# Weight splits on GpSimd: pieces of 256 columns for whole operations, and output weights loaded ahead of a wait

## The chip, the cores and the metric

The kernel runs on the 8 cores of one Trainium2 chip. Four sequences are computed by two cores each; the cores exchange nothing. The metric is the device time in microseconds (us) of one execution, set by the slowest core.

## The reference, cut to what matters

The input is 4 sequences of 512 tokens of width 512, all in float32. Six residual layers follow one another: a routed low-rank layer, an attention, the same low-rank layer again, a dense layer with a mixture of four low-rank experts, a second attention, the dense layer again.

```
x = x + 0.5 * L0_ffn(layernorm(x))      # top-1 of 8 experts of rank 16
x = x + L0_attn(layernorm(x))           # 32 heads of 16, one shared K and V
x = x + 0.5 * L0_ffn(layernorm(x))
x = x + 0.5 * L1_ffn(layernorm(x))      # x @ W_base.T + b, and 4 experts of rank 8
x = x + L1_attn(layernorm(x))           # 32 heads of 16, own K and V, biases
x = x + 0.5 * L1_ffn(layernorm(x))
```

Both attentions are causal, with a bias that falls linearly with distance (a slope for each head). The products with large weights are `x @ Wq`, `x @ Wkv`, `o @ Wo` (first attention), `x @ W_base.T`, `x @ w_qkv.T` and `o @ w_out.T`.

## The kernel before, in words

**Split weights.** A float32 product is made of products of high and low parts. Each weight `w` is kept as a rounded high part `h` (type fp32r) and a low part `l = w - h`. The making of the two parts is called a split: a cast, then a subtraction that reads the weight and the cast. The query and key weights of the first attention are split at the start by ScalarE and VectorE. All others are split by GpSimd: first the output weights of the first attention (raw `o0`, parts `w_o0`, lines 1284 and 1286; 128 partitions x 4 chunks x 512 columns, one cast and one subtraction), then ten halves of 256 columns of the later weights, in the order of the list `HALVES` (`w_q1`, `w_v1`, `w_o1`, `w_k1`, `w_base`). `load_half` brings a half into the one buffer `staged` (128 x 4 x 256). `split_half` casts it (line 1238), waits for that on the semaphore `split1`, subtracts (line 1240), waits again, starts the load of the next half, and for `w_q1` and `w_o1` stores both parts (`cut`) to DRAM, from where they are loaded again later. GpSimd begins with all this when the five head projections of the first attention have been cut (semaphore `lo_done`).

**The first attention.** Its 32 heads are done in 8 units of 4 heads. For a unit TensorE computes masked scores for the row maxima (`max_scores`, lines 548 and 550), VectorE reduces them from PSUM (`maxima`, line 1057), and when all of a unit are reduced `split_max` cuts the maxima in three bfloat16 parts with four small dependent instructions (lines 1068, 1070, 1072, 1074, SBUF to SBUF, each waiting for the one before). TensorE turns them into rows (`max_rows`, line 560), ScalarE copies them out, SyncE writes them into the stack of queries, and the scores for the exponentials (lines 577 to 588) and the value products (line 601) follow. TensorE runs this in one written order: the maxima of unit n+1 are between the scores and values of unit n. So a late `split_max` stops TensorE at line 560. After every second unit VectorE also inverts sums and normalises a chunk of the output (`normalise_chunk`, lines 1091, 1098, 1100, on 128 x 512). The output weights `w_o0` are used by `output` at the end of the last unit.

**The start.** SyncE issues the loads in one queue, from line 1372 on. It then waits until GpSimd has cut the key positions (semaphore `key_cut`, line 1393), writes them into `k_all`, waits for the slopes (`slope_wide`, line 1396), sends them through DRAM (`got_rows`) into the stacks of queries (`load_slopes`), and then loads `o0` and three biases of the second attention (lines 1399 to 1402). After them it loads the stacks of queries (line 387) as the heads' projections come.

Of the kernel before, what the change touches and what calls it, by code (L numbers as in the profile page):

```python
# [22 lines left out]
F32 = mybir.dt.float32  # L23
# [3 lines left out]
ALU = mybir.AluOpType  # L27
# [4 lines left out]
P = 128  # L32
BATCH, SEQ, D = 4, 512, 512
SHARERS = CORES // BATCH
KC = D // P
# [98 lines left out]
def macaron(nc, w, out):  # L134
# [20 lines left out]
    with ctx:  # L155
# [14 lines left out]
        b_qk1 = sb("b_qk1", [P, 2 * CHUNKS])  # L170
        b_o1 = sb("b_o1", [P, D])
        b_v1 = sb("b_v1", [P, CHUNKS])
# [60 lines left out]
        w_q0, w_kv0, Qs0, w_o0, staged, cut = first[0:2], first[2:4], first[4], first[5:7], first[7], first[8:10]  # L233
# [30 lines left out]
        got_raw0 = [sem("got_" + n) for n in ("wkv0", "wq0", "wo0")]  # L264
# [130 lines left out]
        with nc.Block() as block:  # L395
# [820 lines left out]
            def _(pool):  # L1216
# [9 lines left out]
                def split_half(i):  # L1226
# [4 lines left out]
                    else:  # L1231
                        h, l = cut[0][:], cut[1][:]
# [4 lines left out]
                    pool.wait_ge(got_staged, (i + 1) * 16)  # L1237
                    pool.tensor_copy(h, staged[:]).then_inc(split1, 1)
                    pool.wait_ge(split1, 2 * i + 1)
                    pool.tensor_tensor(l, staged[:], h.bitcast(F32), ALU.subtract).then_inc(split1, 1)  # L1240
                    pool.wait_ge(split1, 2 * i + 2)
# [41 lines left out]
                pool.wait_ge(got_raw0[2], 16)  # L1283
                pool.tensor_copy(w_o0[0][:], o0[:]).then_inc(high0, 1)
                pool.wait_ge(high0, 3)
                pool.tensor_tensor(w_o0[1][:], o0[:], w_o0[0][:].bitcast(F32), ALU.subtract).then_inc(low0, 1)
                pool.wait_ge(low0, 3)
# [14 lines left out]
            def _(sp):  # L1302
                def chunks(name):
                    return w[name].rearrange("(c p) m -> p c m", p=P)
# [83 lines left out]
                sp.dma_start(pos_row[:], w["pos_row"].partition_broadcast(P)).then_inc(got_pos, 16)  # L1388
                sp.dma_start(pos_col[:], w["pos_col"]).then_inc(got_pos, 16)

                sp.wait_ge(key_cut, 3)
# [6 lines left out]
                load_slopes(ATT0)  # L1398
                sp.dma_start(o0[:], chunks("wo0")).then_inc(got_raw0[2], 16)
                sp.dma_start(b_qk1[:], w["bqk1"]).then_inc(got_bias, 16)  # L1400
                sp.dma_start(b_v1[:], w["bv1"]).then_inc(got_bias, 16)
                sp.dma_start(b_o1[:], w["bo1"].partition_broadcast(P)).then_inc(got_bias, 16)
                s = AT["m_"]
# [100 lines left out]
```

## Time and profile before

| what | value |
|---|---|
| median of 3 runs | 375.39 us (370.51 to 377.54) |
| the profiled execution, its own time | 373.05 us |
| its span on the slowest core (core 7) | 371.2 us |
| spans of the eight cores | 354.6 to 371.2 us |
| TensorE busy (matmul) | 317.6 us, 86% |
| VectorE busy | 224.4 us, 60% |
| ScalarE busy | 126.0 us, 34% |
| GpSimd busy | 79.9 us, 22% |
| on the chain that ended last: TensorE, VectorE | 64%, 22% |

A span runs from the first to the last instruction of a core; the execution's own time holds a little more around it. In the views PE is TensorE's matmul, PEld its weight load, DVE VectorE, ACT ScalarE, POOL GpSimd, SP SyncE, and SPq the queue of the transfers that SyncE issues. Times are from the start of the span. `PEclk` is the clock granted to TensorE as a share of 2.4 GHz. A row of the timeline has start, duration, engine, line, operation, what it writes and reads with its shape, and in brackets how long its engine had been idle and what ended that.

### The profile page before, as it was taken

The numbers are of one execution on the slowest core, as the hardware profiler recorded it, in microseconds if no ns is written. First come the engines' busy times: TensorE is split into PE (matmuls) and PEld (weight loads), VectorE is DVE, ScalarE is ACT, GpSimd is POOL, SyncE is SP. The second block draws the span as 40 slices with busy tenths as digits, with TensorE's granted clock in tenths as the row PEclk, the third lists the DMA queues.
The fourth block names the chain that finished last, engine by engine and source line by source line (L and its number), as shares of the span: only waits on it lengthen the run. The fifth ranks groups of instructions, "written<-read, shape, count | busy, mean of one in ns | idle before, by whom it ended". The sixth has DMA issues, their size and how long they took to land.

```text
span 371.2 us, 5288 instructions; the slowest of 8 cores (354.6 to 371.2 us)
## 1 busy us (share of the span) xinstructions
PE 317.6 (86%) x1912; PEld 186.3 (50%) x1912; DVE 224.4 (60%) x631; ACT 126.0 (34%) x220; POOL 79.9 (22%) x98
## 2 busy tenths in 40 slices
PE   1956997979999799799978999999839897979596
PEld 1736972333343143134655686789525454545374
DVE  4899438755776866610998626614766685731832
ACT  1251472325554254351011110225474343541010
POOL 1320000973656544300010000003522220000000
PEclk9988667668888678778879896999988998978669
DMA  7633041144655262000081001101621542200001
GB/s 187 192 67 112 21 139 64 59 173 119 205 164 197 70 230 90 20 28 2 0 241 12 3 0 28 30 0 51 206 64 45 152 147 75 82 23 3 0 0 57
DMA packets 22402, 31.15 MB, mean 84 GB/s; under 512 B 6175, under 2 KB 14396, under 8 KB 22115
## 3 DMA queue, kind: packets, MB, share of 16 engines
q1 hardware_dynamic: 18249, 18.23, 17.2%
q0 software_dynamic: 4128, 12.59, 10.3%
q8 instruction: 15, 0.25, 0.3%
q14 instruction: 10, 0.08, 0.1%
HBM read 15.74 MB, written 4.99 MB: 56 GB/s over the span
## 4 chain that ended last, share of the span: by engine, by line
PE 64%; DVE 22%; ACT 4%; issue 4%; DMA 3%; SPq 2%; ACTq 0%; DVEq 0%
PE Y L401 15%; PE S L401 8%; DVE neg_max L1057 8%; PE Y L601 7%; PE Y L548 6%; PE S L585 5%; PE Y L427 4%; PE Y L550 3%; PE S L419 3%; PE S L577 2%; PE S L588 2%; PE Y L471 2%; PE S L610 2%; DMA Qs<-nm_rows 2%; PE Y L448 2%
## 5 line engine op out<-in xcount | busy, mean ns | idle before, releaser
L1057 DVE TENSOR_REDUCE neg_max<-Y 128x1 f32<-128x512 f32 (+3 forms) x136 | 81.1, 653 | 42.0 <-PE Y L550 41.6
L843 ACT ACTIVATE probs<-S 128x1024 f32<-128x1024 f32 (+1 forms) x80 | 62.0, 806 | 35.1 <-PE S L585 14.2
L601 PE MATMUL Y<-probs,vv 128*32 128x128 f32 (+5 forms) x512 | 45.3, 435 | 1.2 <-ACT probs L843 0.9
L387 POOL DMA_DIRECT2D Ks<-k_parts x32 | 16.3, 516 | 96.7 <-DVE k_parts L1046 75.0
L548 PE MATMUL Y<-k_all,Qs 102*128 102x128 bf16 (+3 forms) x128 | 34.5, 354 | 2.9 <-DVE neg_max L1057 2.6
L585 PE MATMUL S<-Qs,k_all 105*128 105x512 bf16 x80 | 33.9, 460 | 0.8 <-ACT probs L843 0.7
L427 PE MATMUL Y<-ident,xhat 128*128 128x128 f32 x88 | 15.7, 333 | 16.5 <-DVE xhat L949 16.5
L548 PE MATMUL Y<-Ks,Qs 102*128 102x256 bf16 (+1 forms) x64 | 19.0, 346 | 7.1 <-DVE neg_max L1057 5.7
L550 PE MATMUL Y<-causal,identb 128*128 128x128 bf16 (+2 forms) x88 | 24.8, 282 | 0.0
L548 PEld LDWEIGHTS Y<-k_all,Qs 102*128 102x128 bf16 x128 | 13.1, 113 | 22.0 <-DVE neg_max L1057 10.1
L585 PEld LDWEIGHTS S<-Qs,k_all 105*128 105x128 bf16 x80 | 8.6, 108 | 29.0 <-issue 14.4
L427 PEld LDWEIGHTS Y<-ident,xhat 128*128 128x128 f32 x88 | 12.8, 172 | 19.7 <-DVE xhat L949 10.8
L577 PE MATMUL S<-Qs,Ks 105*128 105x256 bf16 (+3 forms) x128 | 17.1, 259 | 4.3 <-DMA Qs<-nm_rows 4.3
L601 PEld LDWEIGHTS Y<-probs,vv 128*32 128x32 f32 x512 | 10.7, 114 | 19.8 <-ACT probs L843 11.3
L1111 DVE RECIPROCAL den<-S 128x128 f32<-128x128 f32 x6 | 5.7, 954 | 21.6 <-PE S L610 21.6
L835 ACT CAST nm_rows<-Y 48x128 bf16<-48x128 f32 (+1 forms) x16 | 4.1, 256 | 42.3 <-PE Y L560 42.3
L857 ACT COPY o_raw<-Y 128x512 f32<-128x512 f32 (+1 forms) x16 | 7.7, 479 | 31.4 <-PE Y L601 31.4
L958 DVE TENSOR_TENSOR act_low<-Y,act_high 128x512 fp32r<-128x512 f32 x14 | 9.1, 686 | 14.9 <-ACT act_high L752 14.8
L752 ACT CAST act_high<-Y 128x512 fp32r<-128x512 f32 x14 | 7.8, 590 | 23.8 <-PE Y L427 23.7
L550 PE MATMUL Y<-causal_own,identb 128*128 128x256 bf16 (+1 forms) x48 | 15.5, 323 | 0.0
L588 PE MATMUL S<-causal_t,identb 128*128 128x512 bf16 x32 | 15.1, 473 | 0.0
L752 ACT COPY xT<-Y 128x512 f32<-128x512 f32 x8 | 4.5, 587 | 31.3 <-PE Y L427 31.3
(231 smaller groups left out, 674.2 us busy)
## 6 DMA issues: line engine op xcount, KB each, us to landing
Qs<-q_parts SPq DMA_DIRECT2D x32, 96.0 KB, 2.1
Ks<-k_parts POOLq DMA_DIRECT2D x32, 96.0 KB, 2.2
Qs<-q_parts SPq DMA_DIRECT2D x32, 48.0 KB, 1.9
x<-in_x SPq DMA_DIRECT2D x4, 256.0 KB, 5.2
w_q<-in_wq SPq DMA_DIRECT2D x1, 1024.0 KB, 10.5
w_o<-in_wo SPq DMA_DIRECT2D x1, 1024.0 KB, 7.1
staged<-in_w_q POOLq DMA_DIRECT2D x2, 512.0 KB, 5.0
staged<-in_w_v POOLq DMA_DIRECT2D x2, 512.0 KB, 4.8
```

Of the source, the lines that this page charges most:

```text
L387: eng.dma_start(stack[0:SLOPE0, n % STACKS, j, :], slots[(n % 2) * UH + j::CH]).then_inc(out_sem, 16)
L401: last = pe.matmul(dst, a, b, start=start and i == 0, stop=stop and i == len(factors) - 1)
L427: last = pe.transpose(Y[t][:, k * P:(k + 1) * P], xhat[:, t, k * P:(k + 1) * P], ident[:])
L548: pe.matmul(view[:, i, :], queries(at, n)[0:MAX0, j, tile_of(qt)], keys(at, n, j, MAX0, slice(0, wide)), start=i == 0, stop=False)
L550: pe.matmul(view[:, :, wide - masked:wide], identb[:], mask[:].unsqueeze(1).broadcast_to([P, len(heads), masked]), start=False, stop=True) ...
L577: pe.matmul(bank[:, b, :], keys(at, n, j, USED, tile_of(kt)), queries(at, n)[:, j, kt * at.width:at.queries], start=b == 0, stop=False)
L585: last = pe.matmul(bank, keys(at, n, 0, USED, tile_of(kt)), queries(at, n)[:, :, tile_of(qt)], start=True, stop=qt != kt)
L588: last = pe.matmul(bank, identb[:], causal_t[:].unsqueeze(1).broadcast_to([P, UH, P]), start=False, stop=True)
L601: last = pe.matmul(pO[32 * j:32 * (j + 1), kt * at.width:at.queries], v, probs_for(at, kt, j), start=kt == 0, stop=kt == QT - 1)
L752: act.copy((xT if tag in ("a_", "b_") else act_high)[:, :, tile_of(t)], Y[t][:].rearrange("p (k q) -> p k q", k=KC)).then_inc(s["xt_high"], 1)
L843: act.activation(probs_of(at, kt, members), scores_view(at, i), ACT.Exp, scale=SCORE_SCALE).then_inc(s["exp_done"], 1)
L1057: dve.tensor_reduce(neg_max[:, qt, heads[0]:heads[0] + m], turning[at.at[item] % 3][:, 0:m * wide].rearrange("p (h k) -> p h k", h=m), AX. ...
```

## The change

In `split_half` the cast and the subtraction are each cut in four, one for each of the four chunks of 128 rows, so that one instruction works on 256 columns. The semaphore is counted by the last of the four alone, so there is no wait between pieces. The output weights' cast is cut in four pieces of 512 columns, their subtraction in eight of 256. On SyncE the load of `o0` and of the three biases is moved from behind the slopes to ahead of the wait for `key_cut`.

```diff
@@ -1235,9 +1235,13 @@
                     if name == "w_base":
                         pool.wait_ge(AT["m_"]["proj"], len(HEAD0))
                     pool.wait_ge(got_staged, (i + 1) * 16)
-                    pool.tensor_copy(h, staged[:]).then_inc(split1, 1)
+                    for k in range(KC):
+                        last = pool.tensor_copy(h[:, k], staged[:, k])
+                    last.then_inc(split1, 1)
                     pool.wait_ge(split1, 2 * i + 1)
-                    pool.tensor_tensor(l, staged[:], h.bitcast(F32), ALU.subtract).then_inc(split1, 1)
+                    for k in range(KC):
+                        last = pool.tensor_tensor(l[:, k], staged[:, k], h[:, k].bitcast(F32), ALU.subtract)
+                    last.then_inc(split1, 1)
                     pool.wait_ge(split1, 2 * i + 2)
                     if i + 1 < len(HALVES):
                         load_half(i + 1)
@@ -1281,9 +1285,14 @@
                 pool.wait_ge(AT["m_"]["lo_done"], len(HEAD0))
                 load_half(0)
                 pool.wait_ge(got_raw0[2], 16)
-                pool.tensor_copy(w_o0[0][:], o0[:]).then_inc(high0, 1)
+                for k in range(KC):
+                    last = pool.tensor_copy(w_o0[0][:, k], o0[:, k])
+                last.then_inc(high0, 1)
                 pool.wait_ge(high0, 3)
-                pool.tensor_tensor(w_o0[1][:], o0[:], w_o0[0][:].bitcast(F32), ALU.subtract).then_inc(low0, 1)
+                for k in range(KC):
+                    for half in (slice(0, D // 2), slice(D // 2, D)):
+                        last = pool.tensor_tensor(w_o0[1][:, k, half], o0[:, k, half], w_o0[0][:, k, half].bitcast(F32), ALU.subtract)
+                last.then_inc(low0, 1)
                 pool.wait_ge(low0, 3)
                 for i in range(len(HALVES)):
                     split_half(i)
@@ -1387,6 +1396,10 @@
                 sp.dma_start(w_b1[Z1:Z1 + 1, :], w["b_base"].rearrange("(a d) -> a d", a=1)).then_inc(got_raw1, 16)
                 sp.dma_start(pos_row[:], w["pos_row"].partition_broadcast(P)).then_inc(got_pos, 16)
                 sp.dma_start(pos_col[:], w["pos_col"]).then_inc(got_pos, 16)
+                sp.dma_start(o0[:], chunks("wo0")).then_inc(got_raw0[2], 16)
+                sp.dma_start(b_qk1[:], w["bqk1"]).then_inc(got_bias, 16)
+                sp.dma_start(b_v1[:], w["bv1"]).then_inc(got_bias, 16)
+                sp.dma_start(b_o1[:], w["bo1"].partition_broadcast(P)).then_inc(got_bias, 16)
 
                 sp.wait_ge(key_cut, 3)
                 for k in range(3):
@@ -1396,10 +1409,6 @@
                 sp.dma_start(slope_dram.rearrange("k h t -> h k t"), slope_rows[:]).then_inc(got_rows, 16)
                 sp.wait_ge(got_rows, 16)
                 load_slopes(ATT0)
-                sp.dma_start(o0[:], chunks("wo0")).then_inc(got_raw0[2], 16)
-                sp.dma_start(b_qk1[:], w["bqk1"]).then_inc(got_bias, 16)
-                sp.dma_start(b_v1[:], w["bv1"]).then_inc(got_bias, 16)
-                sp.dma_start(b_o1[:], w["bo1"].partition_broadcast(P)).then_inc(got_bias, 16)
                 s = AT["m_"]
                 load_stack(ATT0, 0)
                 terms_done(sp, ATT0, HEAD0.index(("K", 0)))
```

GpSimd's instructions from the output weights to the second load, before. `w_o_high` and `w_o_low` are the parts of `w_o0`, `cut_high` and `cut_low` those of `w_q1`:

```order
L1284 CAST w_o_high<-w_o 128x2048 [waits got_wo0]
L1286 TENSOR_TENSOR w_o_low<-w_o,w_o_high 128x2048 [waits high0]
L1238 CAST cut_high<-staged 128x1024 [waits got_staged,low0]
L1240 TENSOR_TENSOR cut_low<-staged,cut_high 128x1024 [waits split1]
L1224 DMA staged<-in_w_v 128x4x256 [waits split1]
L1246 DMA w_q_cut<-cut_high 512x1x256
L1246 DMA w_q_cut<-cut_low 512x1x256
```

The same stretch now:

```order
L1289 CAST w_o_high<-w_o 128x512 [waits got_wo0]
L1289 CAST w_o_high<-w_o 128x512 x3
L1294 TENSOR_TENSOR w_o_low<-w_o,w_o_high 128x256 [waits high0]
L1294 TENSOR_TENSOR w_o_low<-w_o,w_o_high 128x256 x7
L1239 CAST cut_high<-staged 128x256 [waits got_staged,low0]
L1239 CAST cut_high<-staged 128x256 x3
L1243 TENSOR_TENSOR cut_low<-staged,cut_high 128x256 [waits split1]
L1243 TENSOR_TENSOR cut_low<-staged,cut_high 128x256 x3
L1224 DMA staged<-in_w_v 128x4x256 [waits split1]
L1250 DMA w_q_cut<-cut_high 512x1x256
L1250 DMA w_q_cut<-cut_low 512x1x256
```

The waits stand where they stood, each ahead of the first piece; behind it three or seven pieces follow with none.

SyncE's queue around the wait for the cut keys, before (`w_o<-in_wo` is the load of `o0`):

```order
L1389 DMA pos_col<-in_pos_col 128x2
L1393 DMA k_all<-key_parts 3x1x512 [waits key_cut]
L1393 DMA k_all<-key_parts 3x1x512 x2
L1396 DMA slope_terms<-slope_rows 32x6x512 [waits slope_wide]
L1317 DMA Qs<-slope_terms 6x10240 [waits got_rows]
L1399 DMA w_o<-in_wo 128x4x512
L1400 DMA b_qk<-in_bqk 128x8
L1401 DMA b_v<-in_bv 128x4
L1402 DMA b_o<-in_bo 128x512
L387 DMA Qs<-q_parts 96x1x512 [waits m_again_done,m_lo_done]
```

The same now:

```order
L1398 DMA pos_col<-in_pos_col 128x2
L1399 DMA w_o<-in_wo 128x4x512
L1400 DMA b_qk<-in_bqk 128x8
L1401 DMA b_v<-in_bv 128x4
L1402 DMA b_o<-in_bo 128x512
L1406 DMA k_all<-key_parts 3x1x512 [waits key_cut]
L1406 DMA k_all<-key_parts 3x1x512 x2
L1409 DMA slope_terms<-slope_rows 32x6x512 [waits slope_wide]
L1326 DMA Qs<-slope_terms 6x10240 [waits got_rows]
L387 DMA Qs<-q_parts 96x1x512 [waits m_again_done,m_lo_done]
```

Four transfers now stand ahead of three waits which they stood behind. No instruction of TensorE, VectorE or ScalarE moves.

## Rows read from the trace of the kernel before

**Rows 1.** All cores: span and granted TensorE clock, core 7.

```profile
core 7: 371.2 us, clock 0.829
```

**Rows 2.** Waits of TensorE on core 7, 60 to 165 us: total, times, longest.

```profile
PE Y L560 <- DVE nm_parts L1074: 8.3, 5, 2.3
```

**Rows 3.** Timeline of GpSimd, core 7: start us, us, engine, line, operation.

```profile
66.23 1.91 POOL L1284 CAST w_o_high<-w_o 128x2048 fp32r<-128x2048 f32 x1
68.23 4.51 POOL L1286 TENSOR_TENSOR w_o_low<-w_o,w_o_high 128x2048 fp32r<-128x2048 f32 x1
72.81 1.04 POOL L1238 CAST cut_high<-staged 128x1024 fp32r<-128x1024 f32 x1
73.92 2.37 POOL L1240 TENSOR_TENSOR cut_low<-staged,cut_high 128x1024 fp32r<-128x1024 f32 x1
...
150.40 1.03 POOL L1238 CAST w_base_high<-staged 128x1024 fp32r<-128x1024 f32 x1 [4.46 <-DMA staged<-in_w_base]
...
185.25 2.03 POOL L1293 MEMSET vv<- 128x512 f32 x4 [31.36 <-PE Y L401]
```

**Rows 4.** Timeline of VectorE, core 7, 60 to 180 us.

```profile
73.30 0.58 DVE L1068 CAST nm_parts<-neg_max 128x16 bf16<-128x16 f32 x1
73.92 0.17 DVE L1070 TENSOR_TENSOR nm_rest<-neg_max,nm_parts 128x16 f32<-128x16 f32 x1
74.12 2.21 DVE L1072 CAST nm_parts<-nm_rest 128x16 bf16<-128x16 f32 x1
...
88.45 0.19 DVE L1072 CAST nm_parts<-nm_rest 128x16 bf16<-128x16 f32 x1
...
99.82 1.06 DVE L1074 TENSOR_TENSOR nm_parts<-nm_rest,nm_parts 128x16 bf16<-128x16 f32 x1
...
117.55 2.66 DVE L1091 TENSOR_TENSOR oT<-oT,den 128x512 f32<-128x512 f32 x1
...
125.29 2.27 DVE L1070 TENSOR_TENSOR nm_rest<-neg_max,nm_parts 128x16 f32<-128x16 f32 x1
...
145.83 0.68 DVE L1091 TENSOR_TENSOR oT<-oT,den 128x512 f32<-128x512 f32 x1
...
151.72 2.21 DVE L1072 CAST nm_parts<-nm_rest 128x16 bf16<-128x16 f32 x1
```

**Rows 5.** Windows, core 7: window, length, busy by engine, PEclk, DMA share, GB/s.

```profile
75.00:86.00 11.00, 9.38 (x59) 4.01 (x60) 6.04 (x10) 4.47 (x7) 7.74 (x7) 0.72 0.46 160
86.00:97.00 11.00, 11.00 (x75) 4.21 (x73) 7.02 (x16) 5.78 (x9) 5.60 (x5) 0.81 0.39 97
...
120.00:132.00 12.00, 8.86 (x42) 2.42 (x45) 8.45 (x15) 3.48 (x6) 6.36 (x6) 0.63 0.35 110
```

**Rows 6.** Core 1: timeline of VectorE at 105 us, and the window behind it.

```profile
105.23 0.96 DVE L1072 CAST nm_parts<-nm_rest 128x16 bf16<-128x16 f32 x1
...
106.00:118.00 12.00, 10.26 (x75) 3.83 (x75) 9.62 (x21) 5.92 (x8) 8.73 (x8) 1.00 0.49 158
```

**Rows 7.** Timelines of GpSimd and VectorE, core 0, 16 to 18 us.

```profile
16.42 1.14 POOL L1263 TENSOR_TENSOR key_parts<-key_rows,key_parts 1x512 bf16<-1x512 f32 x1
17.51 0.54 POOL L1264 MEMSET key_parts<- 1x512 bf16 x1
...
16.70 0.89 DVE L977 TENSOR_SCALAR gate<-number,pick,mx 128x8 f32<-128x8 f32 x1
```

**Rows 8.** Tile `gate` on core 0: count, duration ns min/median/max, starts, form.

```profile
L977 DVE TENSOR_SCALAR gate<-number,pick,mx x4: 281/429/889, 13.7 to 17.5; 128x8 f32<-128x8 f32 x4
```

**Rows 9.** Timeline of SyncE's queue, core 7, up to 80 us.

```profile
23.78 0.40 SPq L1399 DMA_DIRECT2D w_o<-in_wo  x1
...
25.23 1.34 SPq L1402 DMA_DIRECT2D b_o<-in_bo  x1
43.88 2.54 SPq L387 DMA_DIRECT2D Qs<-q_parts  x4
```

**Rows 10.** Waits of SyncE's queue, core 7, up to 70 us.

```profile
SPq L1393 <- POOL key_parts L1264: 4.0, 1, 4.0
```

## The prediction

> **What bounds the kernel now.** I read the spans of the cores first: the slowest is core 7, span 371.2 us at a granted clock of 0.829 [rows 1]. The execution took 373.05 us, 1.85 us more than that span. The median of the three runs shown is 375.39, and they spread over 7 us. My sum is made against 373.05 and its difference is then taken off the median.
>
> The change touches only work that GpSimd does between 65 and 154 us. There TensorE is the engine to follow: it runs one unit of the first attention after another in program order, and of the things it waits for there the largest is the last step of `split_max` on VectorE, 8.3 us in five waits, the longest 2.3 us [rows 2]. So the next view is the timeline of VectorE beside that of GpSimd. The reader is to see small instructions that take ten times their usual time. The cast L1072 of 128x16 elements takes 0.19 us at 88.45, but 2.21 us at 74.12 and again at 151.72. L1070 takes 0.17 us at 73.92 and 2.27 us at 125.29. The product L1091 takes 0.68 us at 145.83 and 2.66 us at 117.55 [rows 4]. Each long one ends within 0.05 us of the end of a GpSimd operation: the one of 74.12 ends at 76.33, GpSimd's subtraction of 73.92 at 76.29 [rows 3, 4]. The reductions L1057, which read PSUM, show nothing of the kind. So VectorE is shut out of something that it shares with GpSimd for as long as one GpSimd instruction runs.
>
> The Trainium skill says so too (SBUF — State Buffer, "Who interferes with whom"): the two engines share one pair of SBUF ports, held by one instruction until it is done. By that rule, the trace agrees, a shorter instruction is a shorter wait.
>
> The sum of these stalls on core 7, each against the short row of its kind: 0.39 (L1068 at 73.30), 2.02 (74.12), 0.89 (L1074 at 99.82, against the 0.17 of the other small subtraction), 1.98 (117.55), 2.10 (125.29), 2.02 (151.72) = 9.4 us [rows 4]. Nearly all of it is on the path, since TensorE waits for this chain.
>
> The stalls also cost clock. In the stretch 86 to 97 us, which has no stall, TensorE is granted 0.81 on this core; in 75 to 86, behind the first stall, 0.72; in 120 to 132, with the worst, 0.63 [rows 5]. At equal work that is 11 x 0.09/0.81 = 1.2 us and 12 x 0.18/0.81 = 2.7 us, 3.9 us together. A short stall seems free of this: on core 1 one of 0.77 us (L1072, 0.96 us at 105.23) is followed by a stretch at clock 1.00 [rows 6].
>
> **What the pieces cost GpSimd.** Cast of 2048 columns 1.91 us, of 1024 columns 1.04: 0.85 ns a column and 0.17 us fixed. Subtraction 4.51 and 2.37: 2.09 ns a column and 0.23 fixed [rows 3]. A cast of 256 columns is then 0.38 us, one of 512 0.60, a subtraction of 256 0.76. Instructions in a row without a wait overlap a little: the memset L1264 starts 0.05 us before the subtraction ahead of it ends [rows 7]. So a half weight is 4 casts in 1.37 us (3 x 0.33 + 0.38, was 1.04) and 4 subtractions in 2.89 us (3 x 0.71 + 0.76, was 2.37), 0.85 us more; ten halves 8.5 us. The output weights: four casts 2.25 us (was 1.91), eight subtractions 5.73 us (was 4.51), 1.6 us more. The last half's cast starts at 150.40, so GpSimd is done at 150.4 + 1.0 + 0.1 + 2.4 = 153.9; with the pieces it ends 10.1 us later, at 164.0, and GpSimd's next work is at 185.25, behind the end of the attention's output [rows 3]; the weights that it makes are used behind that point as well. So the longer chain is hidden behind the attention, with 21 us left. If that cover were gone it would cost the 10.1 us.
>
> **What the pieces give VectorE.** What matters is whether VectorE gets its turn between two pieces that have no wait between them. There is one place that shows it: on core 0 GpSimd's subtraction L1263 ends at 17.56 and the memset L1264 follows with no wait, to 18.05. VectorE's L977 started at 16.70 and took 0.89 us, to 17.59, right behind the subtraction and not behind the memset; the shortest of its kind on that core took 0.28 [rows 7, 8]. So the turn is given. But the next instruction of VectorE finds the next piece running, and waits for that one. `split_max` is four dependent instructions, 0.19 us each with 0.02 between, so it can be caught four times where it was caught once or twice.
>
> *First collision, at 73.3.* GpSimd starts at 66.23; casts to 68.5, wait 0.1, eight subtractions 0.71 apart from 68.6, the seventh ending at 73.6 and the last at 74.3. L1068 arrives at 73.30 and waits for the rest of the seventh: about 0.1 us beyond its own time. L1070 waits for the eighth, 0.5 us. L1072 and L1074 meet casts of 0.38 us: 0.1 each. Together 0.8 us against 2.41. It is the one that can be placed, since nothing ahead of it moves.
>
> *The other six chains.* Their places shift with every change, so they are averaged. A cycle of GpSimd is (150.40 - 72.81)/9 = 8.62 us [rows 3], now 9.47. In whole operations the cast has 12% of it and costs 0.5 + 2.0 us, the subtraction 27% and costs 1.2 on average, and the 0.6 us ahead of the cast 7% and about 2: 0.76 us a chain, 4.6 for six. The rows have 0.89 + 2.10 + 2.02 = 5.0, so the count holds. In pieces: the casts have 14% and cost about 1.0 (0.2, then 0.1 each, then into the subtractions), the subtractions 31% and cost about 1.1 (first wait 0.35, each later one 0.71 - 0.22 = 0.49, at most 1.8, fewer near the end), the stretch ahead 6% at 1.2: 0.55 us a chain, 3.3 for six.
>
> *The two normalising steps in reach* (three instructions each, L1091 was caught for 1.98): hit at 45% for about 1.2 us each, 1.1 us.
>
> Sum of the stalls after: 0.8 + 3.3 + 1.1 = 5.2 us against 9.4, a gain of 4.2 us. Bounds: 0 left (gain 9.4), or every chain in reach in the subtractions (7 x 1.8 + 2 x 1.75 = 16.1 us, a loss of 6.7). The clock: stalls over about 1 us become fewer, and I take 60% of the 3.9 us back, 2.3 us; bounds 0 and 3.9.
>
> A rule of the Trainium skill speaks against this (GPSIMD Engine Reference, "Instruction dispatch"): each of GpSimd's eight cores begins the next instruction as soon as it is done with its share. Where that keeps the ports taken over a run of pieces, there is no turn to be had; that is the second rival below.
>
> **The loads moved ahead on SyncE.** The load of `o0` and three bias loads are issued before the wait for the cut keys. SyncE waits there for 4.0 us [rows 10], and the four issues, which took from 23.78 to 26.57, need 2.8 us: they fit [rows 9]. Behind them in the queue stand the key rows, the slope terms and the stacks' slopes. A megabyte ahead of them delays their landing, but their first use is by the first stack's scores, and these need rows of queries that SyncE begins to load at 43.88, 17 us behind the last of these issues [rows 9]. The weights are read at 66.23, because GpSimd waits for the last head part first; GpSimd does not idle for them there. Value 0, bounds -0.5 and +1 us, the upper one if the picks' small loads, issued just before, were slowed.
>
> **The sum.** 373.05 - 4.2 - 2.3 = 366.55 us for the profiled execution; 6.5 off the median gives 368.9 us, 1.8% faster. A measurement of this kernel can tell about 2%, 7.5 us, from no change.
>
> **The rivals.**
> 1. *Large gain.* The chains fall into GpSimd's idle half or meet casts, and no stall is long enough to lower the clock: 1 to 2 us left, all the clock back, 375.39 - 8 - 3.9 = 363.5 us. For it: core 1's short stall left the clock at 1.00 [rows 6]. Against it: GpSimd would be busy for 45% of its cycle, and TensorE waits for the whole chain and not for one stall.
> 2. *The turn is not given between pieces.* Then four pieces act as one longer operation: 0.3 to 0.5 us more per hit, four or five hits, about 377 us. Against it: core 0's L977 [rows 7]; but those operations work on one partition, and pieces of 128 partitions may overlap more.
> 3. *Slower: caught four times.* `split_max` meets subtractions in most units, each of its four steps waits for a piece, 1.8 us a chain where one whole operation cost 1.2 on average. From six hits of the nine places on (6 x 1.75 = 10.5) it is above the 9.4 us of now; at eight hits it is 4.6 us plus a clock fall of 1.2 to 2.7 more: about 382 us. For it: VectorE's second L977 on core 0 is the pattern. Against it: 45% of the time gives four hits of nine.
>
> **How the numbers follow.** The forecast's own case, 0.49; large gain 0.27; turn not given 0.13; slower 0.11. Of the forecast's case a third passes the 2% (0.15) and the rest stays within; the large gain is faster by over 2% throughout (0.27); rival 2 within 2% nearly always; rival 3 beyond in about 0.07 of its 0.11. Faster 0.42, within 2% 0.51, slower 0.07. The range holds the forecast with most of both neighbours: 361.5 to 377 us.
>
> **What would show it.** In the timeline after: casts of 256 columns near 0.38 us and subtractions near 0.76; VectorE's L1072, L1070 and L1068 at most 0.8 us and none at 2.2; several of them a little long in one chain; the first chain done near 75 us in place of 76.6; GpSimd's last subtraction done by 164; TensorE's waits for L1074 below 5 us. It is wrong if a small VectorE instruction still takes over 1.5 us, if the chain of four takes longer than 3 us, or if the time falls by more than 12 us.

## The result, and the profile after

The changed kernel takes 359.1 us, the median of four runs (355.81 to 359.66), beside 375.42 us for the kernel before on the same chip: a ratio of 0.963, interval 0.958 to 0.968. In some runs of any kernel a few cores show a lower clock and the time is longer, so ratios, and the times in the tables of the experiments, count only the runs without that; the quotient of the two medians above would be 0.957. The forecast was 368.9 us with a range from 361.5: the direction is as forecast, but the time is beyond the range, and the prediction had given a change within 2% the larger chance (0.51). A second pair on another chip gave 358.47 and 367.7 us, ratio 0.974 [0.970, 0.979]. The two medians of the changed kernel lie within 1 us of each other; the kernel before gave medians of 375.4, 371.4, 366.2, 367.7 and 367.9 us in five sets, all runs counted. So part of the first difference lay in the kernel before in that first set.

The cores of the kernel after, one execution of 355.81 us:

```profile
core 0: 350.8 us, clock 0.920
core 1: 353.6 us, clock 0.907
core 2: 352.9 us, clock 0.912
core 3: 346.4 us, clock 0.934
...
core 6: 351.0 us, clock 0.915
core 7: 351.0 us, clock 0.919
```

Core 7, at 371.2 us and 0.829 before [rows 1], is now like the others. All further rows of after are of core 1, the slowest, unless said otherwise. The timeline of GpSimd:

```profile
65.15 2.27 POOL L1289 CAST w_o_high<-w_o 128x512 fp32r<-128x512 f32 x4
67.51 5.51 POOL L1294 TENSOR_TENSOR w_o_low<-w_o,w_o_high 128x256 fp32r<-128x256 f32 x8
73.08 1.43 POOL L1239 CAST cut_high<-staged 128x256 fp32r<-128x256 f32 x4
74.59 2.78 POOL L1243 TENSOR_TENSOR cut_low<-staged,cut_high 128x256 fp32r<-128x256 f32 x4
...
112.28 3.85 POOL L1243 TENSOR_TENSOR cut_low<-staged,cut_high 128x256 fp32r<-128x256 f32 x4
...
162.03 2.87 POOL L1243 TENSOR_TENSOR w_base_low<-staged,w_base_high 128x256 fp32r<-128x256 f32 x4
```

A row of four pieces stands for the one row of [rows 3]. Forecast were 2.25 and 5.73 us for the output weights, 1.37 and 2.89 for a half; the rows say 2.27, 5.51, 1.43 and 2.78. GpSimd's last subtraction ends at 164.9.

The timeline of VectorE, where the kernel before has its long rows [rows 4]:

```profile
61.53 0.20 DVE L1074 TENSOR_TENSOR nm_parts<-nm_rest,nm_parts 128x16 bf16<-128x16 f32 x1
...
72.14 0.25 DVE L1068 CAST nm_parts<-neg_max 128x16 bf16<-128x16 f32 x1
72.42 0.64 DVE L1070 TENSOR_TENSOR nm_rest<-neg_max,nm_parts 128x16 f32<-128x16 f32 x1
73.09 0.43 DVE L1072 CAST nm_parts<-nm_rest 128x16 bf16<-128x16 f32 x1
73.55 0.31 DVE L1074 TENSOR_TENSOR nm_parts<-nm_rest,nm_parts 128x16 bf16<-128x16 f32 x1
...
103.49 0.39 DVE L1068 CAST nm_parts<-neg_max 128x16 bf16<-128x16 f32 x1
103.91 0.64 DVE L1070 TENSOR_TENSOR nm_rest<-neg_max,nm_parts 128x16 f32<-128x16 f32 x1
104.58 0.66 DVE L1072 CAST nm_parts<-nm_rest 128x16 bf16<-128x16 f32 x1
105.27 0.65 DVE L1074 TENSOR_TENSOR nm_parts<-nm_rest,nm_parts 128x16 bf16<-128x16 f32 x1
...
142.16 0.20 DVE L1074 TENSOR_TENSOR nm_parts<-nm_rest,nm_parts 128x16 bf16<-128x16 f32 x1
```

At 72 us the chain has lost 0.9 us (0.07 + 0.47 + 0.24 + 0.11), and it is done at 73.86. At 103.5 it is caught four times in a row, each time for the rest of one piece, and loses 0.20 + 0.47 + 0.47 + 0.45 = 1.6 us. That is the worst chain shown here; the largest loss of a single step of `split_max` is 0.61 us, over all cores.

What TensorE waits for from 60 to 160 us (total, times, longest):

```profile
PE Y L560 <- DVE nm_parts L1074: 7.0, 7, 2.2
PE Y L548 <- DVE neg_max L1057: 2.9, 3, 1.6
```

Core 7 has 6.8 us in seven such waits where it had 8.3 in five [rows 2]. Over the cores the wait at L560 went from 10.1 to 7.0 us in the mean. What remains is mostly not stall: the four steps take 0.8 us with no one in the way, eight times.

The clock, in windows of core 0 of the kernel after (busy by engine, then PEclk):

```profile
73.00:83.00 10.00, 9.04 (x72) 3.80 (x73) 7.19 (x14) 5.92 (x8) 7.23 (x14) 1.00 0.39 132
93.00:103.00 10.00, 8.03 (x66) 3.16 (x66) 6.28 (x14) 4.26 (x8) 7.22 (x13) 1.00 0.60 195
123.00:133.00 10.00, 9.65 (x82) 3.90 (x74) 7.12 (x16) 5.92 (x8) 5.45 (x12) 1.00 0.34 98
```

**A table over the cores.** One execution of each kernel, mean of the eight cores, worked out from VectorE's timelines. *Units*: from the start of L1074 in the first unit to that in the eighth (61.53 to 142.16 above, 80.6 us). *Lost*: what VectorE's instructions took in that stretch above the median of their kind and shape in the kernel before. *Long*: units in which it lost over 1.2 us. *Span*: mean of the cores, and the slowest.

| kernel | units | lost | long | span | slowest |
|---|---|---|---|---|---|
| before | 89.5 | 9.5 | 3.2 | 363.2 | 371.2 |
| before, again (e15) | 89.3 | 11.2 | 3.9 | 362.5 | 367.3 |
| after | 79.8 | 4.5 | 0.6 | 350.4 | 353.6 |
| after, again (e14) | 79.4 | 4.1 | 0.5 | 352.2 | 354.7 |

So 9.7 and 9.9 us of the gain, of 12.8 and 10.3 us in the mean span, lie in this stretch. TensorE does the same matmuls in it each time (492 in the traces of most cores). In the second pair its idle time there fell from 15.0 to 9.2 us and its busy time from 74.3 to 70.2 us, in the first pair from 12.8 to 9.1 and from 76.7 to 70.7 us (means of the eight cores). The fall of the busy time is what the clock gave.

### The profile page after: what moved, and what is told of

Read it like the earlier page. It is cut to its first block, busy times and chain, and to the rows that moved or that the text cites. A ratio compares the mean times of both kernels' runs of the same rounds, so it can differ in the third digit from the quotient of the medians.

```text
span 353.6 us, 5358 instructions; the slowest of 8 cores (346.4 to 353.6 us)
## 1 busy us (share of the span) xinstructions
PE 297.6 (84%) x1912; PEld 177.3 (50%) x1912; DVE 220.3 (62%) x631; ACT 125.8 (36%) x220; POOL 91.2 (26%) x168
## 3 DMA queue, kind: packets, MB, share of 16 engines
q1 hardware_dynamic: 18249, 18.23, 17.6%
## 4 chain that ended last, share of the span: by engine, by line
PE 55%; DVE 28%; DMA 5%; ACT 4%; issue 4%; SPq 3%; ACTq 0%; DVEq 0%
PE Y L401 14%; DVE neg_max L1057 12%; PE S L401 8%; PE Y L601 6%; PE Y L548 5%; PE S L585 3%; PE Y L427 3%; PE S L577 2%; PE S L419 2%; PE Y L550 2%; PE Y L448 2%; DMA x<-in_x 2%; PE Y L471 2%; SPq L387 2%; DMA Qs<-nm_rows 2%
## 5 line engine op out<-in xcount | busy, mean ns | idle before, releaser
L601 PE MATMUL Y<-probs,vv 128*32 128x128 f32 (+5 forms) x512 | 40.6, 392 | 1.3 <-ACT probs L843 0.9
L548 PE MATMUL Y<-k_all,Qs 102*128 102x128 bf16 (+3 forms) x128 | 30.8, 320 | 4.1 <-DVE neg_max L1057 3.5
L585 PE MATMUL S<-Qs,k_all 105*128 105x512 bf16 x80 | 29.6, 403 | 1.0 <-ACT probs L843 0.7
L427 PE MATMUL Y<-ident,xhat 128*128 128x128 f32 x88 | 14.9, 321 | 17.2 <-DVE xhat L949 17.2
L550 PE MATMUL Y<-causal,identb 128*128 128x128 bf16 (+2 forms) x88 | 22.9, 260 | 0.0
L427 PEld LDWEIGHTS Y<-ident,xhat 128*128 128x128 f32 x88 | 12.0, 165 | 20.5 <-DVE xhat L949 12.0
L548 PEld LDWEIGHTS Y<-k_all,Qs 102*128 102x128 bf16 x128 | 11.8, 102 | 20.4 <-DVE neg_max L1057 9.8
L601 PEld LDWEIGHTS Y<-probs,vv 128*32 128x32 f32 x512 | 10.3, 110 | 18.6 <-ACT probs L843 9.3
L935 DVE BATCH_NORM_STATS2 ln_stats<-x 128x6 f32<-128x512 f32 x20 | 13.0, 682 | 3.3 <-DMA x<-in_x 3.2
```

The source lines that it names most:

```text
L427: last = pe.transpose(Y[t][:, k * P:(k + 1) * P], xhat[:, t, k * P:(k + 1) * P], ident[:])
L548: pe.matmul(view[:, i, :], queries(at, n)[0:MAX0, j, tile_of(qt)], keys(at, n, j, MAX0, slice(0, wide)), start=i == 0, stop=False)
L550: pe.matmul(view[:, :, wide - masked:wide], identb[:], mask[:].unsqueeze(1).broadcast_to([P, len(heads), masked]), start=False, stop=True) ...
L585: last = pe.matmul(bank, keys(at, n, 0, USED, tile_of(kt)), queries(at, n)[:, :, tile_of(qt)], start=True, stop=qt != kt)
L601: last = pe.matmul(pO[32 * j:32 * (j + 1), kt * at.width:at.queries], v, probs_for(at, kt, j), start=kt == 0, stop=kt == QT - 1)
L935: return dve.bn_stats(stats[:, t, :], x_of(tag)[:, t, :])
```

## The experiments

Each ratio is against the kernel before, run on the same chip. Edits are against the changed kernel unless said otherwise.

**The parts alone.** *e1*: the loads back behind the slopes; *e17* is the same kernel again, with more rounds. *e2*: the reverse, the kernel before with the four loads moved.

```diff
-                sp.dma_start(o0[:], chunks("wo0")).then_inc(got_raw0[2], 16)
...
                 sp.wait_ge(key_cut, 3)
...
                 load_slopes(ATT0)
+                sp.dma_start(o0[:], chunks("wo0")).then_inc(got_raw0[2], 16)
```

> The changed kernel with the four loads back behind the slopes: only the pieces remain. Theory A (the whole gain is VectorE's shorter stalls and the clock that TensorE keeps because no wait of it is long): as the changed kernel, 356 to 362 us, ratio to before 0.955 to 0.970, no VectorE instruction stalled over 0.8 us in the first attention. Theory B (the stalls give only the 4 to 5 us of their own length, and the rest of the 14 us came from the loads moved ahead): 368 to 372 us, ratio 0.98 to 0.99.

> The changed kernel with the four loads back behind the slopes, again, since its first comparison left too few readings. If the loads are worth nothing, the ratio is that of the changed kernel's second comparison, 0.970 to 0.979; if they are worth the 0.8% that the loads alone showed, 0.978 to 0.986.

> The kernel before with only the four loads moved ahead. Theory A: no change, 373 to 378 us, ratio 0.99 to 1.01, stalls of 2.0 us as before. Theory B: 363 to 369 us, ratio 0.97 to 0.98.

Measured: e1's five runs spread from 356.8 to 377.8 us and gave no ratio; its profile has two cores at a clock of 0.85 and tells nothing of the time (it is of use further down). e17: 359.75 us, 0.978 [0.972, 0.983], units 79.5, lost 4.2, long 0.9: as after. e2: 366.60 us, 0.992 [0.984, 1.000], lost 8.5, long 2.9: little less than before, and its core 0 still has the stall:

```profile
73.10 2.21 DVE L1072 CAST nm_parts<-nm_rest 128x16 bf16<-128x16 f32 x1
```

The pieces carry the gain. The intervals of e17 and of the whole change (0.970 to 0.979) overlap, and that of e2 reaches 1: the loads are worth between nothing and 0.8%, which these runs don't resolve. The units of e2's one profile are 85.9 us, 3.5 us shorter than in both profiles of the kernel before; with the pieces in place the same loads change nothing there (79.5 us without them, 79.8 and 79.4 with them). Why the units of e2 are shorter stays open.

*e3*: casts whole, subtractions in pieces. *e4*: casts in pieces, subtractions whole. *e5*: pieces in the output weights alone, both operations of the ten halves whole.

Shown are the edits to the halves; those to the output weights are alike.

```diff
 e3
-                    for k in range(KC):
-                        last = pool.tensor_copy(h[:, k], staged[:, k])
-                    last.then_inc(split1, 1)
+                    pool.tensor_copy(h, staged[:]).then_inc(split1, 1)
 e4
-                    for k in range(KC):
-                        last = pool.tensor_tensor(l[:, k], staged[:, k], h[:, k].bitcast(F32), ALU.subtract)
-                    last.then_inc(split1, 1)
+                    pool.tensor_tensor(l, staged[:], h.bitcast(F32), ALU.subtract).then_inc(split1, 1)
```

> The changed kernel with whole casts (1.03 us, the output weights' 1.91) and subtractions in pieces. If what matters is that no stall is long enough to lower the clock, the longest stall is now the 1.0 us of a cast, and the time stays near the changed kernel, 358 to 364 us. If each us of GpSimd instruction length costs alike, it is a third of the way back, 363 to 367 us.

> The changed kernel with casts in pieces and whole subtractions (2.35 us, the output weights' 4.5). Stalls of 2.0 us and more remain: under theory A most of the gain is gone, 369 to 377 us, with the clock below 0.9 behind such stalls. Under the rival that the number of instructions or the casts matter, 359 to 366 us.

> The changed kernel with pieces in the output weights alone, the ten halves in whole operations. If most of the gain is the first collision, which every core has at the same place (2.4 us and the clock behind it), the time is half way to the changed kernel and the seven units take 84 to 86 us. If the gain is spread over the halves, they take 86 us or more, with stalls of 2.0 us in two or three units of each core.

| run | us | ratio | units | lost | long |
|---|---|---|---|---|---|
| e3 | 363.23 | 0.983 [0.971, 0.995] | 83.8 | 5.6 | 2.1 |
| e4 | 361.82 | 0.980 [0.966, 0.993] | 82.4 | 6.5 | 2.2 |
| e5 | 365.63 | 0.994 [0.990, 0.998] | 89.7 | 11.0 | 3.8 |

e5 shows that pieces in the output weights alone bring nearly nothing. It does not take the collision at 73 us away: the output weights now take longer, and the first chain meets the whole cast and the whole subtraction of the first half behind them. On its core 0 the chain loses 3.5 us (0.61 + 0.88 + 2.00), where it lost 2.1 in e15:

```profile
74.54 2.35 POOL L1240 TENSOR_TENSOR cut_low<-staged,cut_high 128x1024 fp32r<-128x1024 f32 x1
74.74 2.20 DVE L1074 TENSOR_TENSOR nm_parts<-nm_rest,nm_parts 128x16 bf16<-128x16 f32 x1
```

What that collision is worth can be read from the timelines in the same way as the column *lost*: from L1074 of the first unit to L1074 of the second VectorE lost 2.4 and 2.3 us in the two profiles of the kernel before, and 0.9 in both of after. That is 1.5 us of the 5 to 7 us of stalls that went.

e4 was a miss: whole subtractions should have kept the time at 369 us or more. The rows of its core 5 show why the first chain was spared:

```profile
72.22 0.29 DVE L1070 TENSOR_TENSOR nm_rest<-neg_max,nm_parts 128x16 f32<-128x16 f32 x1
72.55 0.32 DVE L1072 CAST nm_parts<-nm_rest 128x16 bf16<-128x16 f32 x1
72.91 0.32 DVE L1074 TENSOR_TENSOR nm_parts<-nm_rest,nm_parts 128x16 bf16<-128x16 f32 x1
```

The chain met casts. Four casts in pieces take 0.4 us longer than one, so GpSimd's whole chain shifts against VectorE's, and which operation a chain meets changes with it. Each half of the change is then an edit of size and of phase, and e3 and e4 can't be told apart.

**Smaller pieces, and a wait between them.** *e7*: pieces of 128 columns in the halves and in the output weights' subtraction. *e13*: 128 columns in the subtractions of the first five halves alone. *e11*: GpSimd waits on a semaphore after each piece of a half.

```diff
 e7
-                        last = pool.tensor_copy(h[:, k], staged[:, k])
+                        for q in (slice(0, D // 4), slice(D // 4, D // 2)):
+                            last = pool.tensor_copy(h[:, k, q], staged[:, k, q])
 e11
+                        if k:
+                            pool.wait_ge(pieces, made[0])
                         last = pool.tensor_copy(h[:, k], staged[:, k])
+                        if k < KC - 1:
+                            made[0] += 1
+                            last.then_inc(pieces, 1)
```

> The changed kernel with pieces of 128 columns in the ten halves and in the output weights' subtraction. One piece is then some 0.27 us (cast) and 0.5 us (subtraction), each with its fixed part, so GpSimd's chain is 10 us longer again and ends near 170 us, about when the output of the attention needs VectorE. Stalls per VectorE instruction fall from 0.46 to about 0.25 us, but more are caught: theory: 355 to 361 us, within 1% of the changed kernel. Rival (shorter is always better): 350 to 355 us. Rival (the longer chain loses its cover): 362 us or more.

> The changed kernel with the subtractions of the first five halves in pieces of 128 columns, the rest as it is. GpSimd's chain grows by about 2.5 us, not 10, and ends before the layer norm behind the first attention, where the kernel with 128 columns throughout lost what it had won. Theory: seven units of 78 to 79 us (80 in the changed kernel), the stage behind them unchanged, 0.5 to 1.5 us faster than the changed kernel. Rival: no difference, since the stalls that go are below what TensorE notices.

> The changed kernel with a semaphore wait between the pieces of the halves (each piece waits for the one before). The leapfrog theory, that VectorE is given one turn at each boundary and is caught again by the next piece: a wait of 0.05 to 0.1 us leaves room for at most one more small instruction, so the stalls fall a little (4.5 us to 3 or 4), GpSimd's chain grows by 3 to 6 us; time within 1% of the changed kernel. If the turn were given only with a wait, the stalls would halve.

| run | us | ratio | units | lost | long |
|---|---|---|---|---|---|
| e7 | 359.29 | 0.981 [0.974, 0.989] | 77.6 | 1.8 | 0.0 |
| e13 | 358.27 | 0.975 [0.969, 0.981] | 77.9 | 3.6 | 0.5 |
| e11 | 360.62 | 0.982 [0.976, 0.988] | 78.3 | 3.8 | 1.0 |

e7 does what its size says in the units, 2.2 us shorter than after and 2.7 us less lost, and no more in the total. The timeline of GpSimd on its core 1, and TensorE's wait from 160 to 190 us:

```profile
174.88 3.33 POOL L1245 TENSOR_TENSOR w_base_low<-staged,w_base_high 128x128 fp32r<-128x128 f32 x8
178.27 2.19 POOL L1304 MEMSET vv<- 128x512 f32 x4
```

```profile
PE Y L427 <- DVE xhat L949: 5.8, 3, 2.3
```

GpSimd ends at 178.2 and not at 164.9, and TensorE waits 5.8 us for the normalised rows where the kernel after has 2.9: the 21 us of cover that the forecast counted are nearly used up, and the work goes into a stage where VectorE has other small chains on the path. That this eats the 2.2 us is not shown; no run tried it by itself. e13 keeps GpSimd's chain shorter, and its total isn't better either. In e11 a wait costs 0.12 us (four pieces 1.78 us where they took 1.43), and the stalls are those of after: VectorE needs no wait between pieces to get its turn.

**Is there a cost behind a long wait?** Extra reductions of VectorE (their results are used by nothing) stand ahead of `split_max`: in *e9* in three units, in *e10* in seven. They were meant as 6.2 us in each kernel. But reductions in a row overlap, and in the traces they put the chain off by 1.79 us three times in e9 (5.4 us) and by 0.81 us seven times in e10 (5.7 us). The first of e9, on core 0:

```profile
72.11 1.87 DVE L1071 TENSOR_REDUCE spare<-x 128x1 f32<-128x512 f32 x3
73.90 0.38 DVE L1073 CAST nm_parts<-neg_max 128x16 bf16<-128x16 f32 x1
```

*e12* is e9 with eight matmuls without use ahead of TensorE's wait in those three units. *e16* is the kernel before with five such matmuls in seven units.

```diff
 e9
+DELAYS = {n: [512, 512, 512] for n in (1, 3, 5)}
...
+                    for wide in ([] if at.own_k else DELAYS.get(n, [])):
+                        dve.tensor_reduce(spare[:, spared[0]:spared[0] + 1], x[:, 0, 0:wide], AX.X, ALU.max)
+                        spared[0] += 1
 e10
+DELAYS = {n: [512, 140] for n in range(1, 8)}
 e12, beside e9's
+                    for _ in range(8 if n in DELAYS and not at.own_k else 0):
+                        pe.matmul(turning[at.at[item] % TURNS][:].rearrange("p (k q) -> p k q", q=P), identb[:],
+                                  identb[:].unsqueeze(1).broadcast_to([P, 512 // P, P]), start=True, stop=True)
                     pe.wait_ge(s["max_split"], n + 1)
```

> The changed kernel with three extra reductions of 0.69 us (SBUF, one input, no use of their result) ahead of split_max in units 1, 3 and 5 of the first attention: 6.2 us of delay in three long ones, without GpSimd. If a long wait of TensorE also costs clock, each adds some 1.5 us behind it: the first attention's seven units grow by 10 to 11 us (from 80 us in the changed kernel to 90), and their clock falls below 0.9. If a delay costs its own length only, they grow by 6.2 us, to 86.

> The same 6.2 us of delay dealt out as seven delays of 0.9 us (one reduction of 512 columns and one of 140, in each of units 1 to 7). By the clock theory most of them cost only their length: the seven units grow by 6 to 8 us, 2 to 4 us less than with few long ones. If a delay costs its own length only, both kernels are alike.

> The kernel with few long delays, and in the delayed units eight matmuls without use (4 x 128 columns, 1.8 us at full clock) where TensorE waits for split_max. The delays are as long as before; only TensorE is busy through most of each. If what costs behind a long stall is the clock that TensorE loses by standing idle, the seven units are 3 to 5 us shorter than without the filling, near 86 us. If the cost has another cause, or the filling delays the work behind it, they are the same or longer.

> The kernel before with five matmuls without use (1.1 us at full clock) ahead of TensorE's wait for split_max in units 1 to 7. The stalls stay as long as they were. If about half of what the stalls cost is the clock behind them (three long ones a core at 1.5 us), the fillers take most of it back and cost 0.6 us in each unit that had no long wait: seven units 2 to 4 us shorter than in the kernel before, clock at 1.00 behind stalls of 2 us. If the clock falls for another reason, they are longer by 3 to 4 us.

| run | us | ratio | units | lost (without the added) | span, mean |
|---|---|---|---|---|---|
| e9 | 365.16 | 0.999 [0.995, 1.002] | 88.0 | 3.9 | 358.3 |
| e10 | 363.09 | 0.992 [0.986, 0.998] | 86.5 | 4.4 | 359.7 |
| e12 | 363.61 | 0.994 [0.988, 0.999] | 84.5 | 3.9 | 357.0 |
| e16 | 367.61 | 1.004 [1.000, 1.009] | 90.3 | 10.6 | 362.6 |

Windows of core 0, e9 first and then e12; those of after are above:

```profile
73.00:83.00 10.00, 7.50 (x53) 3.21 (x53) 5.54 (x12) 3.24 (x5) 7.47 (x15) 0.83 0.37 130
93.00:103.00 10.00, 7.87 (x45) 2.80 (x44) 6.32 (x15) 4.96 (x7) 7.53 (x13) 0.83 0.69 218
123.00:133.00 10.00, 7.50 (x53) 3.27 (x53) 5.89 (x12) 3.30 (x6) 6.10 (x12) 0.83 0.26 80
```

```profile
73.00:83.00 10.00, 8.94 (x69) 3.91 (x68) 7.15 (x16) 4.63 (x7) 6.76 (x12) 1.00 0.34 108
93.00:103.00 10.00, 9.59 (x67) 3.91 (x66) 7.56 (x16) 5.19 (x7) 7.02 (x13) 1.00 0.68 215
123.00:133.00 10.00, 9.68 (x75) 3.90 (x74) 7.39 (x16) 5.92 (x8) 5.01 (x9) 1.00 0.55 188
```

Behind each of the three long waits of e9 the mean clock is 0.83, that is, part of the window at 1.2 GHz and the rest at 2.4; with TensorE kept busy it is 1.00. The same work then takes the stretch of e12 3.5 us less than that of e9, about 1.2 us for each long wait, though its TensorE has more to do. Against after, e9 is 8.2 us longer for 5.4 us added, 0.9 us more for each long wait (10 to 11 us were expected, a miss in size). e10 is 6.7 us longer for 5.7 added in short waits. Set against that, a long wait costs 0.6 us more than its length. TensorE's records say where this comes from. With the same matmuls it is busy 70.7 us in the units of after, 72.4 in e10, 75.3 in e9 and, the added ones left out, 70.0 in e12; its idle time grows from 9.1 to 14.1 us in e10 and to 12.7 in e9. So each long wait of e9 costs 1.5 us of clock, part of which is hidden, as a slower TensorE waits less elsewhere. By these runs the clock behind a long wait costs 0.6 to 1.5 us. In the totals the effect is at the edge of what is measured: e12 is 1.6 us and e10 2.1 us faster than e9, with intervals that overlap, and the mean span of e10's one profile is even 1.4 us longer than that of e9.

e16 was a miss. Its clock is kept: the mean clocks of its cores are 0.910 to 0.935 against 0.895 to 0.908 in e15. The windows of core 0, e15 first, then e16:

```profile
73.00:83.00 10.00, 6.29 (x46) 2.63 (x46) 5.36 (x8) 2.36 (x4) 6.00 (x6) 0.83 0.54 157
123.00:133.00 10.00, 8.75 (x48) 2.65 (x48) 6.60 (x11) 2.37 (x4) 6.01 (x6) 0.66 0.40 131
```

```profile
73.00:83.00 10.00, 6.99 (x57) 3.15 (x58) 5.81 (x10) 4.30 (x6) 7.06 (x7) 1.00 0.54 184
123.00:133.00 10.00, 7.82 (x62) 3.35 (x61) 6.00 (x11) 3.90 (x6) 7.28 (x6) 1.00 0.51 170
```

Yet its units are 1 us longer. Five matmuls take about 1.2 us (eight take 1.89 in e12), and in three units of seven there is no long stall to hide them. The clock alone, bought that way, pays for its price and no more.

**The two kernels again.** *e14* is the changed kernel, *e15* the kernel before, unaltered.

> The changed kernel once more, beside the kernel before on this chip. The first comparison gave 0.963; the kernel before has since read 371 and 366 us on other chips, so part of that gap may have been the chip. If the change is worth what its parts show (stalls 5 us, clock behind long stalls 4 to 5 us, the slowest core less far from the others 1 to 4 us), the ratio is 0.965 to 0.975. If the first comparison flattered it, 0.975 to 0.985.

> The kernel before, with a profile of its own on another chip. It read 375 us in the first comparison and 371, 366 and 368 in the later ones. If the first profile is typical, the seven units take 87 to 91 us with 8 to 10 us of stalls and three long ones on each core, and what made 375 was two cores that never got TensorE's full clock in that stage. If the stalls themselves vary that much, they are 6 to 8 us here and the units 84 to 87.

Measured: e14 358.47 us, 0.974 [0.970, 0.979]; e15 367.37 us, 1.000 [0.996, 1.004]. The stalls of e15's core 0, whose eighth chain starts L1074 at 153.80 where after has 142.16:

```profile
73.04 2.21 DVE L1072 CAST nm_parts<-nm_rest 128x16 bf16<-128x16 f32 x1
...
108.41 0.88 DVE L1070 TENSOR_TENSOR nm_rest<-neg_max,nm_parts 128x16 f32<-128x16 f32 x1
109.33 0.18 DVE L1072 CAST nm_parts<-nm_rest 128x16 bf16<-128x16 f32 x1
109.55 2.20 DVE L1074 TENSOR_TENSOR nm_parts<-nm_rest,nm_parts 128x16 bf16<-128x16 f32 x1
...
125.32 2.22 DVE L1068 CAST nm_parts<-neg_max 128x16 bf16<-128x16 f32 x1
...
151.04 2.30 DVE L1068 CAST nm_parts<-neg_max 128x16 bf16<-128x16 f32 x1
```

Here no core is slow as a whole, and the clock of core 0 from 73 to 83 us is 0.83 where core 7 of the first profile had 0.72 [rows 5]. From 60 to 180 us that core 7 had a mean clock of 0.76 (first row), core 7 of e15 has 0.90:

```profile
60.00:180.00 120.00, 108.33 (x611) 41.92 (x610) 72.59 (x135) 48.59 (x66) 54.23 (x40) 0.76 0.32 105
```

```profile
60.00:180.00 120.00, 100.36 (x619) 40.95 (x620) 77.81 (x144) 48.61 (x66) 54.54 (x40) 0.90 0.32 105
```

## Why the prediction came out too small

**What bounds, and the mechanism: as said.** Small VectorE instructions ended with GpSimd's operations before, and end with its pieces now. The turn is given at each boundary without a wait, and VectorE is caught again by the next piece; the chain at 103.49 is the pattern drawn for rival 3, and it costs 1.6 us where 1.8 was named. The Trainium skill (GPSIMD Engine Reference, "Instruction dispatch") has each of the eight cores go on to the next instruction when its own share is done, and by that VectorE might not have been let in. The rows of 128 partitions at 103.49 show a turn after each piece, and e11, which makes GpSimd wait between pieces, loses as much (3.8 us against 4.5 and 4.1): rival 2 is out.

**GpSimd's costs: as said**, within 0.22 us for each group of pieces; its end was forecast for 164.0 and is 164.9.

**First collision: as said.** 0.9 us lost on core 1 where 0.8 was forecast. Core 7's chain starts at 71.85 and not at 73.30, but the change did not move it: in the mean of the cores it starts at 72.2 and 72.6 us in the two profiles of the kernel before and at 72.0 and 72.5 in those of after. Core 7 was late in the first profile.

**Stalls that remain: nearly.** 5.2 us were forecast, for the seven chains and the normalising steps; 4.5 and 4.1 us are lost. In the kernel before 9.4 us were counted on core 7; the cores' mean is 9.5, and 11.2 in its second profile. The term of 4.2 us measured 5.0 (9.5 - 4.5) and 7.1 us (11.2 - 4.1), of which TensorE's idle time shows 3.7 and 5.8 us. One reading behind the count was off: not each long row ends with a GpSimd operation. L1091 of 117.55 ends at 120.21, and the subtraction beside it ended at 119.66 (117.32 + 2.34), so that step did most of its own work after it was let in.

**The clock: too small.** 2.3 us were taken, 60% of 3.9, with the thought that stalls over 1 us only become fewer. They are nearly gone: 0.6 long units a core in place of 3.2. What the units gained beyond the stalls is 9.7 - 5.0 = 4.7 and 9.9 - 7.1 = 2.8 us. For the same matmuls TensorE's busy time fell by 4.1 us in the second pair, where no core was held low, and by 6.0 in the first. There is another way to read it. Take the kernels before, after, e1 to e4 and e7, and for each unit its length less what it lost, against the median for a unit at full speed: behind a unit that lost under 1 us the excess is 0.25 to 0.42 us in the mean (220 units), behind one that lost over 1.5 us it is 1.2 to 1.8 us (54 units; two cores each of before and e1, held at a low clock, are left out). That is about 1.1 us more for each long stall, and so 2.6 x 1.1 = 2.9 us, or 3.4 x 1.1 = 3.7 us for the second pair. With e9, e10 and e12 (0.6 to 1.5) it is 1.6 to 5.1 us. The busy time is the most direct of these: by it the term was undersized by 1.8 us in the second pair, and rival 1's clock of 3.9 us was the better value, though its condition (1 to 2 us of stalls left) did not hold.

**The step that failed: "its difference is then taken off the median".** The sum was made on core 7, and all that the change could remove was read from its stalls. But core 7 was 8.0 us above the mean of the cores (371.2 against 363.2), with a clock of 0.81 even in the stretch without a stall [rows 5], where core 1 of the same execution has 1.00 [rows 6]. In the kernel after, the slowest is 3.2 us above the mean. So 4.8 us of the first pair's 17.6 us between the slowest spans is the spread between cores; in the second pair it is 4.8 - 2.5 = 2.3 us. The forecast had no term for it.

Core 7 and its neighbour core 6 were held low from the start: up to 60 us, ahead of GpSimd's weight splits, they have a clock of 0.83 where the six others have 0.88 to 0.91. The stalls are not needed for that. In e1 no step of `split_max` loses more than 0.58 us, and yet its core 2 (core 3 has 0.83) has this from 0 to 60 us, and a span of 363.2 us beside 351.0 to 355.8 on the six undisturbed cores:

```profile
0.00:60.00 60.00, 44.28 (x235) 33.94 (x235) 42.44 (x151) 22.77 (x38) 7.41 (x22) 0.82 0.47 121
```

So the spread of the first pair is not a gain that pieces can be counted on for: in the second pair the median fell by 9.2 us, where 6.5 was forecast. The sum for a core, 6.5 us, has to be set against 12.8 and 10.3 us in the mean span: 9.7 and 9.9 in the units, the rest (3.1 and 0.4 us) elsewhere, where the change does nothing and the same kernel differs by as much from one execution to the next.

**The loads: as far as can be told.** Nothing was forecast, and 0 to 0.8% is what the runs leave; the shorter units of e2 are not explained.

**Signs.** L1068, L1070 and L1072 at most 0.8 us: they are (0.80 on core 7). First chain done near 75: it is done at 73.9. GpSimd done by 164: 164.9. TensorE's waits for L1074 below 5 us: 7.0, a miss. The forecast took the whole 8.3 us for stalls, while much of it is the chain's own 0.8 us in each unit, which pieces don't touch. The time fell by more than 12 us in the first pair, the bound at which the text called itself wrong; in the second it fell by 9.2.

**Left open.** Why two cores of the first profile before, and two of e1, were held at a lower clock; how much of the clock term is real in the total, since the one run that keeps the clock through the stalls, e16, pays for it with added matmuls; and what the pieces of casts and of subtractions give singly, since each shifts the phase.

## What to carry to other kernels

Where two engines exclude each other instruction by instruction, look at what a small instruction on the critical chain can meet, and cut the other engine's long instructions, which needs no wait between pieces; stop where the growing total leaves its cover. At 128 columns the units still got shorter here and the total did not, though it is not shown that the lost cover is why. Price a long wait of TensorE with the clock behind it, some 1 us here, and not by its length alone. Make the sum on the mean of the cores and look at the slowest core's distance from it as a term of its own: a single profiled execution may hold one that the next does not have.

## What the runs showed of the hardware

- GpSimd pays too when both want their turn. The four subtractions at 112.28 took 3.85 us and not 2.78, beside three long instructions of VectorE on core 1:

```profile
112.46 1.10 DVE L1091 TENSOR_TENSOR oT<-oT,den 128x512 f32<-128x512 f32 x1
113.59 0.84 DVE L1098 CAST act_high<-oT 128x512 fp32r<-128x512 f32 x1
114.46 1.09 DVE L1100 TENSOR_TENSOR act_low<-oT,act_high 128x512 fp32r<-128x512 f32 x1
```

  L1091 takes 0.68 us undisturbed [rows 4]. Before, on core 7, it waited 2 us more and GpSimd's whole subtraction beside it (from 117.32) took 2.34 us as ever; with pieces the two take turns.
- A semaphore wait of GpSimd for its own last piece cost 0.12 us; without one the pieces overlap by 0.05 us or so.
- A full clock can be kept through a wait by matmuls without use, and bought nothing here (e16).
